# A GCN bias moved from VectorE into the matrix product, with the order lists of a four-layer GNN kernel written anew

## The chip, the cores and the metric

The kernel runs on 8 cores of one Trainium2 chip. The 64 graphs are shared out, 8 to a core, and every core runs the same program on its own graphs with the same weights. There is no traffic between cores. The metric is the device time of one execution in microseconds, that of the slowest core; lower is better.

## The reference

Each graph has 128 nodes with 256 features (`x`), a 128x128 matrix `adj` and a node mask. Four layers follow each other, each with a residual and a layer norm:

```python
x = _layernorm(x + hypergraph_net(x, adj, W1, b1, gamma, beta, W2, b2))
x = _layernorm(x + graph_attention(x, adj, W, a))
x = _layernorm(x + gcn(x, adj, W, b))
x = _layernorm(x + gated_attention(x, adj, mask, Wqk, Wv))
```

The change touches the third layer (numbered 2 in the code). There `A` is 1 where `adj` is nonzero or on the diagonal, `deg` the row sums of `A`, `dinv = deg ** -0.5`, and

```python
norm = dinv[:, None] * A * dinv[None, :]
out  = tanh(norm @ (x @ W) + b)
```

All is float32 and of float32 accuracy.

## The kernel before, in words

The 8 graphs of a core (`NGRAPH`) are 4 groups (`NG`) of 2 graphs (`G`). Each piece of work is a small function ("step") that is called with a group number: `agg:1` is step `agg` for group 1. Each engine has its own written list of steps (`PE_ORDER`, `DVE_ORDER`, `ACT_ORDER`, `POOL_ORDER`), which `run` calls in turn. Nothing reorders them at run time: an engine works through its list strictly, and a step waits on semaphores counted up by the steps of the other engines. PE is TensorE, DVE is VectorE, ACT is ScalarE, POOL is GpSimd.

Products come in two sorts. A plain float32 product leaves two MATMUL records for each product; a split one uses three float32r products of rounded high and low parts (`FT_hi`, `FT_lo`, `w_hi`, `w_lo`; `split_product`, L346), one record each. Each group owns two PSUM banks.

The steps that the change and the prediction touch:

- Head. `g_sum` (PE, L364) sums the rows of `g_part`, which `g_parts` (DVE, L600 and L603) makes from `raw_w2` and gamma when the load of `raw_w2` has landed; `W2_center` (DVE, L619) needs `g_sum`. `b_parts` and `b_sum` do the like with beta. `ha`, `hb` (PE, L346 or L352) are the two halves of the hidden layer of a group, `px` (L428) what comes before them, `px_low` (DVE, L699) makes `FT_lo` for `ha`. `HTB_of` (POOL, L1032) scales the incidence for `S_product` (PE, L405), `AT_of` (POOL, L1037) makes `A`. `ya`, `yb` (L473, L476) and `py` (L498) end layer 0. `wa_product` (L379) makes two extra weight columns, and `wa_cols` copies them.
- Layer 1 ends with `hp` (PE, L531), `h_exp` (ACT, L969), `v1_pos`, `v1` (DVE, L796, L803), `scale1` (POOL, a chain of four small operations) and `norm1` (graph 0 on DVE, L744, graph 1 on ACT, L987).
- Layer 2 for a group: `nx` (PE, L538) multiplies the features with `ATd`, `nx_copy` (ACT, L898) copies the result out of PSUM, `agg` (PE, L352) multiplies with `raw_gcn`, `agg_b` (DVE, L812) computes `ps * dinv + gcnb_row` into `V`, `tanh` (ACT, L973) runs over both graphs in place, `v2` (POOL, L1100) adds `X`, `v2_stat` (DVE, L725 and L729) takes the moments, then `scale2` (POOL) and `norm2` (DVE and ACT). `V` and `Y` are the halves of the buffer `VY`.
- Layer 3: `x3T` (PE, L504) and `z` (PE, L553) need `norm2`; `x3_high` (ACT, L902) and `x3_low` (DVE, L699) feed `u` and `v` (PE, L346), 6 float32r products for each graph; `z_of` (ACT) copies `z`, `uz` (DVE, L823), `wrows` (PE, L575), `w_max` (DVE, L829), `e_col` (ACT), `p_sum` (PE, L580), `p_of` (DVE), `v3` (DVE, L841 and moments), `scale3`, `norm3` and the store.

The lines of layer 2 that go away are these:

```python
T.scalar_tensor_tensor(V[:, g, q, :], graph_rows(g, q), dinv[:, g, q:q + 1], gcnb_row[:],
                       ALU.mult, ALU.add).then_inc(s_aggb, 1)
```

## Time and profile before

| | us |
|---|---|
| median of 3 runs | 105.12 |
| the runs | 104.62, 105.12, 105.87 |
| the profiled execution, its own time | 105.67 |
| its span, core 4, the slowest | 103.2 |
| spans of the other cores | 99.7 to 101.6 |

The span runs from the first to the last instruction of a core; 2.5 us of the time lie outside it. Of the span TensorE is busy 88%, VectorE 73%, ScalarE 55%, GpSimd 54%. The views below are of core 4. In a timeline row the first number is the start in us from the span's beginning, the second the time taken by all the instructions merged in the row, and the bracket holds the engine's idle time before it and what ended it.

### The profile page before, as it was taken

How to read it: one execution, taken by the hardware profiler on the slowest of the kernel's cores; microseconds unless marked ns; L12 is line 12 of the kernel's file. 1: busy time of each engine (PE TensorE's matmuls, PEld its weight loads, DVE VectorE, ACT ScalarE, POOL GpSimd, SP SyncE). 2: the span in 40 equal slices, each digit the busy share in tenths (PEclk: the TensorE clock that was granted, in tenths of full speed). 3: DMA queues.
4: the chain of work that ended last, by engine and by line, in shares of the span. 5: the costliest groups of instructions: out<-in, count | busy, mean ns of one | idle time of the engine just before them, and what ended most of it. 6: DMA issues, size and time to landing. Idle time of an engine off the chain costs nothing.

```text
span 103.2 us, 1896 instructions; the slowest of 8 cores (99.7 to 103.2 us)
## 1 busy us (share of the span) xinstructions
PE 90.8 (88%) x582; PEld 81.2 (79%) x582; DVE 75.1 (73%) x274; ACT 56.5 (55%) x142; POOL 55.9 (54%) x104
## 2 busy tenths in 40 slices
PE   5998982999999999899999999998899999999200
PEld 4788861989999999799896869887789889999200
DVE  1584709992477667972666979899689888999970
ACT  5016156008986761844939999995574763643020
POOL 2020000725959999999999622434979254134450
PEclk9999999999999999999999999999999999999965
DMA  2889998983000000000000000000000000004214
GB/s 79 122 211 111 238 267 141 190 287 100 0 0 0 0 0 10 0 0 0 0 10 0 0 0 0 3 0 0 0 0 0 6 0 0 0 6 102 102 61 142
DMA packets 5017, 5.64 MB, mean 55 GB/s; under 512 B 1168, under 2 KB 3728, under 8 KB 5008
## 3 DMA queue, kind: packets, MB, share of 16 engines
q1 hardware_dynamic: 5008, 5.52, 22.7%
q8 instruction: 5, 0.08, 0.3%
q14 instruction: 4, 0.03, 0.1%
HBM read 4.47 MB, written 1.05 MB: 54 GB/s over the span
## 4 chain that ended last, share of the span: by engine, by line
POOL 33%; DVE 19%; PE 12%; DMA 11%; ACT 10%; issue 7%; SPq 3%; POOLq 1%; DVEq 0%; ACTq 0%
DMA raw_w<-in_w_t 11%; POOL rstd L1080 6%; DVE bn L725 4%; POOL r_lo L1023 4%; POOL VY L1055 4%; POOL xb L1050 4%; PE ps L473 3%; PE ps L346 3%; POOL VY L1100 2%; DVE VY L841 2%; DVE X L744 2%; POOL vare L1076 2%; POOL dinv L1044 2%; ACT VY L973 2%; PE ps L389 2%
## 5 line engine op out<-in xcount | busy, mean ns | idle before, releaser
L987 ACT ACTIVATE X<-VY,nmr,rstd 128x256 f32<-128x256 f32 x15 | 9.0, 602 | 10.9 <-POOL nmr L1083 10.9
L1076 POOL TENSOR_TENSOR vare<-mv,eps 128x2 f32<-128x2 f32 x15 | 3.6, 237 | 16.6 <-DVE mv L729 16.6
L725 DVE BATCH_NORM_STATS2 bn<-VY 128x6 f32<-128x256 f32 x32 | 12.0, 414 | 0.4 <-POOL VY L1100 0.4
L1080 POOL TENSOR_TENSOR rstd<-vare,neg_half 128x2 f32<-128x2 f32 x15 | 10.5, 701 | 0.0
L922 ACT ACTIVATE r<-ps,b_sb 128x256 f32<-128x256 f32 x16 | 6.7, 473 | 6.7 <-PE ps L352 3.4
L744 DVE TENSOR_SCALAR X<-VY,mv,rstd 128x256 f32<-128x256 f32 x17 | 6.9, 407 | 3.7 <-POOL rstd L1080 3.0
L346 PE MATMUL ps<-wuv_hi,FT_hi 128*128 128x256 f32 x32 | 9.6, 299 | 0.0
L346 PE MATMUL ps<-wuv_hi,FT_lo 128*128 128x256 f32 x32 | 9.0, 281 | 0.0
L346 PE MATMUL ps<-wuv_lo,FT_hi 128*128 128x256 f32 x32 | 9.0, 281 | 0.0
L1032 POOL TENSOR_TENSOR HTB<-HT,Binv 128x256 f32<-128x256 f32 x2 | 1.2, 614 | 14.2 <-DVE Binv L659 14.2
L882 ACT ACTIVATE S<-ps 128x256 f32<-128x256 f32 x4 | 1.5, 384 | 12.8 <-PE ps L405 12.8
L352 PE MATMUL ps<-raw_gcn,FTP 128*128 128x256 f32 x32 | 7.8, 385 | 0.7 <-ACT FTP L898 0.7
L357 PE MATMUL ps<-ones 128*128 128x256 f32 x18 | 6.8, 535 | 1.2 <-DVE ones L590 1.2
L352 PE MATMUL ps<-raw_gat,FTP 128*128 128x258 f32 x32 | 7.6, 380 | 0.0
L346 PE MATMUL ps<-FT_hi,w_hi 128*128 128x256 f32 x24 | 7.6, 316 | 0.0
L476 PE MATMUL ps<-w_hi,r_hi 128*128 128x258 f32 x24 | 7.3, 303 | 0.0
L352 PEld LDWEIGHTS ps<-raw_gcn,FTP 128*128 128x128 f32 x32 | 5.8, 190 | 1.8 <-ACT FTP L898 1.1
L1100 POOL TENSOR_TENSOR VY<-VY,X 128x512 f32<-128x512 f32 x4 | 5.2, 1297 | 3.6 <-ACT VY L973 3.6
L476 PE MATMUL ps<-w_hi,r_lo 128*128 128x258 f32 x24 | 6.8, 283 | 0.0
L476 PE MATMUL ps<-w_lo,r_hi 128*128 128x258 f32 x24 | 6.8, 283 | 0.0
L346 PE MATMUL ps<-FT_lo,w_hi 128*128 128x256 f32 x24 | 6.8, 282 | 0.0
L346 PE MATMUL ps<-FT_hi,w_lo 128*128 128x256 f32 x24 | 6.7, 281 | 0.0
(144 smaller groups left out, 292.9 us busy)
## 6 DMA issues: line engine op xcount, KB each, us to landing
raw_w<-in_w_t SPq DMA_DIRECT2D x2, 512.0 KB, 9.3
out_x<-X SPq DMA_DIRECT2D x3, 256.0 KB, 2.6
adj_run<-in_adj_t SPq DMA_DIRECT2D x2, 256.0 KB, 7.3
...
```

Source lines behind the costliest of these rows:

```text
L346: last = mm(dst, left(s, k), right(w, k), start=k == 0 and n == 0, stop=k == KD - 1 and n == len(PARTS) - 1)
L352: last = mm(dst, left(k), right(k), start=k == 0, stop=k == KD - 1)
L357: mm(ps[:, SPARE, 0:D], ones[:, 0:N], ones[:], start=True, stop=True)
L476: last = mm(dst, R[s][:, g, k, q, :], W2[w][:, k, :], start=k == 0 and n == 0, stop=k == KH - 1 and n == len(PARTS) - 1)
L725: T.bn_stats(bn6[:, layer, g, q, :], V[:, g, q, :]).then_inc(s_bn[layer], 1)
L744: T.tensor_scalar(X[:, g, q, :], V[:, g, q, :], mv[:, layer, g, q, 0:1], rstd[:, layer, g, q:q + 1], ALU.subtract, ALU.mult).then_inc(s_xn ...
L922: last = A(r[:, g, m, :, :].rearrange("p q n -> p (q n)"), hidden_rows(g, m), ACT.Relu, bias=b1_sb[:, m:m + 1])
L987: A(X[:, g, q, :], V[:, g, q, :], ACT.Identity, scale=rstd[:, layer, g, q:q + 1], bias=nmr[:, layer, g, q:q + 1]).then_inc(s_xna[layer], 1)
L1023: P.tensor_tensor(R[1][:, g, back, :, :], r[:, g, back, :, :], R[0][:, g, back, :, :].bitcast(fp32), ALU.subtract).then_inc(s_rlo_b, 1)
L1076: P.tensor_tensor(vare[:, layer, g, :], mv[:, layer, g, :, 1], eps[:], ALU.add).then_inc(s_vare[layer], 1)
L1080: P.tensor_tensor(rstd[:, layer, g, :], vare[:, layer, g, :], neg_half[:, 0:G], ALU.pow).then_inc(s_rstd[layer], 1)
L1100: P.tensor_tensor(V[:, g, :, :], V[:, g, :, :], X[:, g, :, :], ALU.add).then_inc(s_v2, G)
```

## The change

The bias joins the accumulation in PSUM. Since `tanh(dinv * (P + b / dinv))` is wanted and `1 / dinv` is the root of the degree, `agg` adds to `P` the product of a column of degree roots and the row `b`. To keep float32 accuracy in a float32r product, both are split into a high and a low part, which gives three rows for each graph, and all 8 graphs lie in one set of 24 partitions, where each graph's left operand has zeros in the rows of the others. Thus `agg` gets one float32r product more for each graph (24 rows deep, 256 columns). `tanh` then reads PSUM itself, one graph at a time, with `dinv` as scale. `agg_b` is gone. New are `degree_roots` and `bias_rows` (DVE), one transpose at the end of `wa_product` (PE) and one masked copy in `wa_cols` (DVE). The bias is loaded into 24 partitions instead of 128. The buffers of the new operands are unused parts of `R`. All four order lists are written anew.

```diff
+        idle = [R[s][0:3 * NGRAPH, 0, :, :, :].rearrange("p k q n -> p (k q n)") for s in range(2)]
+        roots = idle[0].rearrange("p (j n) -> p j n", n=N)
+        bias_hi, bias_parts = idle[1][:, 0:D], idle[1][:, D:2 * D]
...
-            sp.dma_start(gcnb_row[:], gcn_b.unsqueeze(0).to_broadcast([N, D])).then_inc(l_gcnb, 16)
+            sp.dma_start(gcnb_row[:], gcn_b.unsqueeze(0).to_broadcast([3 * NGRAPH, D])).then_inc(l_gcnb, 16)
...
-                last.then_inc(s_wamm, 1)
+                pe.wait_ge(s_roots, 3)
+                nc.tensor.transpose(ps[0:3 * NGRAPH, SPARE, ROOTS:ROOTS + N],
+                                    root_parts[:].rearrange("p j c -> p (j c)").bitcast(fp32), ident[:]).then_inc(s_wamm, 1)
...
             def agg(g):
+                pe.wait_ge(l_gcn, 16)
+                pe.wait_ge(s_bias, 5)
                 pe.wait_ge(s_fthi[2], done(g))
-                pe.wait_ge(l_gcn, 16)
-                for q in range(G):
-                    plain_product(graph_rows(g, q), lambda k: FTP[:, g, k, q, :],
-                                  lambda k: raw_gcn[:, k, :]).then_inc(s_agg, 1)
+                for q in range(G):
+                    for k in range(KD):
+                        mm(graph_rows(g, q), FTP[:, g, k, q, :], raw_gcn[:, k, :], start=k == 0, stop=False)
+                    mm(graph_rows(g, q), root_rows(g * G + q), bias_parts, start=False, stop=True).then_inc(s_agg, 1)
...
                 T.tensor_copy(raw_gat[:, :, D:D + 2], cols).then_inc(s_wa, 1)
+                dve.wait_ge(s_bias, 1)
+                T.tensor_tensor(roots, ps[0:3 * NGRAPH, SPARE, ROOTS:ROOTS + N].unsqueeze(1).to_broadcast([3 * NGRAPH, NGRAPH, N]),
+                                own_rows[:].unsqueeze(2).to_broadcast([3 * NGRAPH, NGRAPH, N]), ALU.mult).then_inc(s_wa, 1)
+
+            def degree_roots():
+                dve.wait_ge(s_dinv, 1)
+                T.tensor_tensor(root[:], deg[:].rearrange("p g q -> p (g q)"), dinv[:].rearrange("p g q -> p (g q)"),
+                                ALU.mult).then_inc(s_roots, 1)
+                dve.wait_ge(s_roots, 1)
+                T.tensor_copy(root_parts[:, :, 0::2], root[:].unsqueeze(2).to_broadcast([N, NGRAPH, 2])).then_inc(s_roots, 1)
+                dve.wait_ge(s_roots, 2)
+                T.tensor_tensor(root_parts[:, :, 1], root[:], root_parts[:, :, 0].bitcast(fp32), ALU.subtract
+                                ).then_inc(s_roots, 1)
+
+            def bias_rows():
...
+                T.reduce_sum(own_rows[:], picked, AX.X).then_inc(s_bias, 1)
+                T.reduce_sum(low_row[:], picked[:, :, 2], AX.X).then_inc(s_bias, 1)
+                T.tensor_copy(bias_hi, gcnb_row[:]).then_inc(s_bias, 1)
...
+                T.scalar_tensor_tensor(bias_parts, gcnb_row[:], low_row[:, 0:1], bias_hi.bitcast(fp32), ALU.mult,
+                                       ALU.add).then_inc(s_bias, 1)
...
-            def agg_b(g):
-                dve.wait_ge(l_gcnb, 16)
-                dve.wait_ge(s_dinv, 1)
-                for q in range(G):
-                    dve.wait_ge(s_agg, each(g, q))
-                    T.scalar_tensor_tensor(V[:, g, q, :], graph_rows(g, q), dinv[:, g, q:q + 1], gcnb_row[:],
-                                           ALU.mult, ALU.add).then_inc(s_aggb, 1)
...
             def tanh(g):
-                act.wait_ge(s_aggb, done(g, G))
-                A(V[:, g, :, :], V[:, g, :, :], ACT.Tanh).then_inc(s_th, G)
+                for q in range(G):
+                    act.wait_ge(s_agg, each(g, q))
+                    A(V[:, g, q, :], graph_rows(g, q), ACT.Tanh, scale=dinv[:, g, q:q + 1]).then_inc(s_th, 1)
```

Of the order lists these two stretches of TensorE's show the kind of edit:

```diff
-    ha:0 px:1 hb:0 g_sum ha:1 ya:0 yb:0 S_product:2 b_sum hb:1 D_rows:2 S_product:3 ss:0 px:2 D_rows:3 qk_product
+    hb:0 ha:1 g_sum hb:1 S_product:2 ya:0 b_sum yb:0 D_rows:2 S_product:3 ss:0 px:2 qk_product ha:2 py:0 D_rows:3
...
-    agg:1 nx:2 agg:2 nx:3 z:0 x3T:0 agg:3 u:0 x3T:1 z:1 x3T:2 wrows:0 z:2 u:1 u:2 wrows:1 p_sum:0 v:0 p_sum:1
+    agg:1 nx:2 z:0 x3T:0 agg:2 nx:3 u:0 agg:3 wrows:0 x3T:1 z:1 v:0 u:1 x3T:2 p_sum:0 z:2 wrows:1 z:3 x3T:3 u:2
```

On VectorE, in the head, the rows stand so before (a row is one instruction, or several alike; from `PT_of:1`, then `W1_low`, the four of `g_parts`, `px_low:1`, the second half of the graphs' incidence, `W2_center`, `b_parts`):

```order
L679 TENSOR_TENSOR PT<-S,ps 128x256
L648 TENSOR_TENSOR w1_lo<-raw_w1,w1_hi 128x1024
L600 TENSOR_SCALAR g_part<-raw_w2,gamma_sb 128x256
L603 SCALAR_TENSOR_TENSOR g_part<-raw_w2,gamma_sb,g_part 128x256 x3
L699 TENSOR_TENSOR FT_lo<-ps,FT_hi 128x512
L654 TENSOR_SCALAR HT,Be<-adj_run 128x128 x2
L644 COPY HTB<-adj_run 128x4
L659 RECIPROCAL Binv<-Be 128x2
L619 SCALAR_TENSOR_TENSOR raw_w2c<-raw_w2,gamma_sb,ps 128x256 x4
```

And so now, on the same engine and place:

```order
L723 TENSOR_TENSOR PT<-S,ps 128x256
L692 TENSOR_TENSOR w1_lo<-raw_w1,w1_hi 128x1024
L743 TENSOR_TENSOR FT_lo<-ps,FT_hi 128x512
L617 TENSOR_SCALAR g_part<-raw_w2,gamma_sb 128x256
L620 SCALAR_TENSOR_TENSOR g_part<-raw_w2,gamma_sb,g_part 128x256 x3
L698 TENSOR_SCALAR HT,Be<-adj_run 128x128 x2
L688 COPY HTB<-adj_run 128x4
L698 TENSOR_SCALAR HT,Be<-adj_run 128x128 x2
L703 RECIPROCAL Binv<-Be 128x2
L636 SCALAR_TENSOR_TENSOR raw_w2c<-raw_w2,gamma_sb,ps 128x256 x4
```

`FT_lo` of group 1, which `ha:1` needs, moved ahead of `g_parts`, and the incidence of group 3 moved up between that of group 2 and `W2_center`; GpSimd's `AT_of:1` moved ahead of `HTB_of:2`.

On TensorE, in layer 2, the rows from `hp:3` on stand so before:

```order
L531 MATMUL ps<-VY,score 128x256 x2
L352 MATMUL ps<-raw_gcn,FTP 128x256 x4
L538 MATMUL ps<-ATd,X 128x128 x4
L352 MATMUL ps<-raw_gcn,FTP 128x256 x4
L538 MATMUL ps<-ATd,X 128x128 x4
L553 MATMUL ps<-X,adjTm 128x256 x2
L504 MATMUL ps<-ident,X 128x128 x4
L352 MATMUL ps<-raw_gcn,FTP 128x256 x4
```

And now, where `r_lo,r_hi` are the bias parts and the degree roots in their borrowed buffers:

```order
L546 MATMUL ps<-VY,score 128x256 x2
L563 MATMUL ps<-raw_gcn,FTP 128x256 x2
L564 MATMUL ps<-r_lo,r_hi 128x256
L563 MATMUL ps<-raw_gcn,FTP 128x256 x2
L564 MATMUL ps<-r_lo,r_hi 128x256
L553 MATMUL ps<-ATd,X 128x128 x4
L570 MATMUL ps<-X,adjTm 128x256 x2
L519 MATMUL ps<-ident,X 128x128 x4
L563 MATMUL ps<-raw_gcn,FTP 128x256 x2
L564 MATMUL ps<-r_lo,r_hi 128x256
```

Each graph's two products with `raw_gcn` are followed by a bias product, and `z:0` and `x3T:0` moved between `nx:2` and `agg:2`.

On ScalarE, from `norm1:1` on, before (`wh_scaled:3`, `nx_copy:1`, `h_exp:3`, `norm1:2`, `tanh:0`):

```order
L987 ACTIVATE X<-VY,nmr,rstd 128x256
L964 ACTIVATE VY<-ps,erec 128x256 x2
L898 ACTIVATE FTP<-ps 128x512
L969 ACTIVATE VY<-ps 128x256 x2
L987 ACTIVATE X<-VY,nmr,rstd 128x256
L973 ACTIVATE VY<-VY 128x512
```

And now:

```order
L1024 ACTIVATE X<-VY,nmr,rstd 128x256
L1010 ACTIVATE VY<-ps,dinv 128x256 x2
L1000 ACTIVATE VY<-ps,erec 128x256 x2
L934 ACTIVATE FTP<-ps 128x512
L944 ACTIVATE ATd<-AT,dinv 128x128 x2
L1005 ACTIVATE VY<-ps 128x256 x2
L1024 ACTIVATE X<-VY,nmr,rstd 128x256 x2
```

`tanh:0`, now two instructions, moved ahead of `wh_scaled:3`, and `ATd_of:3` moved down to stand ahead of `h_exp:3`.

## Rows read from the trace of the kernel before

**Rows 1.** The page: busy us, and slices of the span in tenths.

```profile
PE 90.8 (88%) x582; PEld 81.2 (79%) x582; DVE 75.1 (73%) x274; ACT 56.5 (55%) x142; POOL 55.9 (54%) x104
...
PE   5998982999999999899999999998899999999200
...
DVE  1584709992477667972666979899689888999970
...
PEclk9999999999999999999999999999999999999965
```

**Rows 2.** The cores: span, mean granted TensorE clock.

```profile
core 3: 101.6 us, clock 0.976
core 4: 103.2 us, clock 0.979
```

**Rows 3.** Waits of TensorE, 17 to 60 us: total, times, longest.

```profile
PE ps L364 <- DVE g_part L603: 2.3, 1, 2.3
PE ps L498 <- DVE VY L769: 0.5, 2, 0.3
```

**Rows 4.** Timeline of TensorE on core 3, 12 to 19 us.

```profile
13.98 1.89 PE L352 MATMUL ps<-FTP,raw_w 128*128 128x256 f32 x8
...
15.71 0.59 PE L364 MATMUL ps<-g_part,mean_sq 128*128 128x256 f32 x2
```

**Rows 5.** The chain that ended last: start, us, what.

```profile
3.77 11.55 DMA raw_w<-in_w_t
...
17.48 0.67 PE ps L364 x2
18.14 1.53 PE ps L346 x12
19.68 3.48 PE ps L473 x16
...
97.44 0.47 DVE VY L841
...
100.26 0.41 DVE X L744
```

**Rows 6.** Groups of instructions: busy us, mean ns of one.

```profile
L346 PE MATMUL ps<-wuv_hi,FT_lo 128*128 128x256 f32 x32 | 9.0, 281 | 0.0
...
L725 DVE BATCH_NORM_STATS2 bn<-VY 128x6 f32<-128x256 f32 x32 | 12.0, 414 | 0.4 <-POOL VY L1100 0.4
...
L812 DVE SCALAR_TENSOR_TENSOR VY<-ps,dinv,gcnb_row 128x256 f32<-128x256 f32 x8 | 3.5, 478 | 0.0
...
L964 ACT ACTIVATE VY<-ps,erec 128x256 f32<-128x256 f32 x8 | 3.4, 476 | 0.1
...
L973 ACT ACTIVATE VY<-VY 128x512 f32<-128x512 f32 x4 | 2.5, 623 | 0.4 <-DVE VY L812 0.4
```

**Rows 7.** Timeline of layer 2, 66 to 77 us.

```profile
71.33 1.27 POOL L1100 TENSOR_TENSOR VY<-VY,X 128x512 f32<-128x512 f32 x1 [1.30 <-ACT VY L973]
...
71.96 0.88 DVE L812 SCALAR_TENSOR_TENSOR VY<-ps,dinv,gcnb_row 128x256 f32<-128x256 f32 x2
...
72.56 1.99 PE L352 MATMUL ps<-raw_gcn,FTP 128*128 128x256 f32 x8 [0.69 <-ACT FTP L898]
```

**Rows 8.** Timeline of TensorE from 37 to 45 and from 92 us.

```profile
39.16 0.28 PE L476 MATMUL ps<-w_lo,r_hi 128*128 128x258 f32 x1
39.28 0.28 PE L476 MATMUL ps<-w_hi,r_lo 128*128 128x258 f32 x1
...
43.20 1.13 PE L498 MATMUL ps<-VY,PT 128*128 128x256 f32 x4 [0.30 <-DVE VY L769]
...
95.66 0.28 PE L346 MATMUL ps<-wuv_hi,FT_lo 128*128 128x256 f32 x1
```

**Rows 9.** Busy us of each engine in two stretches.

```profile
60.00:83.40 23.40, 22.67 (x133) 19.41 (x132) 20.24 (x75) 18.27 (x49) 13.04 (x32) 1.00 0.00 1
83.40:97.00 13.60, 12.65 (x105) 12.37 (x103) 13.09 (x50) 5.65 (x16) 4.32 (x15) 1.00 0.14 40
```

More of the change, by code:

```diff
@@ new lines @@
+    PT_first PT_of:1 W1_low px_low:1 g_parts HT_of:2 weights_of:1 HT_of:3 B_inv:2 W2_center b_parts B_inv:3 D_inv:2
+    r_high_b:1 PT_of:2 D_inv:3 h_var:0 px_low:2 b2_halved r_high_a:1 y_of:0 r_low_a:1 v0:0 PT_of:3 degrees mask_of:1
+    bias_rows r_high_a:2 norm0:0 r_low_a:2 h_var:1 r_high_b:2 degree_roots y_of:1 wa_cols px_low:3 v0:1 r_high_a:3
+    h_var:2 r_low_a:3 r_high_b:3 y_of:2 norm0:1 v0:2 h_var:3 e_mask:0 norm0:2 y_of:3 e_rec:0 v0:3 smask_cols
+    e_mask:1 v1_pos:0 norm0:3 e_rec:1 v1:0 e_mask:2 norm1:0 v1_pos:1 e_rec:2 v1:1 e_mask:3 v1_pos:2 e_rec:3 norm1:1
@@ L35 @@
+    e_exp:1 norm0:3 wh_cols:2 wh_scaled:1 x1_copy:3 score_of:2 h_exp:1 e_exp:2 norm1:0 wh_cols:3 wh_scaled:2
+    nx_copy:0 score_of:3 h_exp:2 e_exp:3 norm1:1 tanh:0 wh_scaled:3 nx_copy:1 ATd_of:3 h_exp:3 norm1:2 norm2:0
+    nx_copy:2 z_of:0 tanh:1 x3_high:0 norm1:3 tanh:2 nx_copy:3 norm2:1 tanh:3 x3_high:1 norm2:2 z_of:1 e_col:0
+    norm2:3 x3_high:2 z_of:2 x3_high:3 e_col:1 z_of:3 norm3:0 e_col:2 norm3:1 e_col:3 norm3:2
 """
 POOL_ORDER = """
-    identity AT_of:0 HTB_of:2 sq_sum:0 HTB_of:3 W2_low xb_of:0 h_rstd:0 sq_sum:1 deg_rsqrt xb_of:1 r_low_b:1
@@ L843, in v3 @@
                 statistics(3, g, s_v3)
-            run((const, g_parts, b_parts, W2_center, b2_halved, wa_cols, smask_cols, degrees, weights_of, W1_low, HT_of,
+            run((const, g_parts, b_parts, W2_center, b2_halved, wa_cols, degree_roots, bias_rows, smask_cols, degrees, weights_of, W1_low, HT_of,
                  B_inv, HTB_dve, D_inv,
                  PT_of, PT_first, px_scaled, mask_of, px_low, x3_low, r_high_a, r_high_b, r_low_a, norm0, norm1, norm2, norm3, h_var, y_of,
-                 v0, e_mask, e_rec, v1_pos, v1, agg_b, v2_stat, uz, w_max, p_of, v3), DVE_ORDER)
+                 v0, e_mask, e_rec, v1_pos, v1, v2_stat, uz, w_max, p_of, v3), DVE_ORDER)
         @block.scalar
```

67 lines of the change are left out of this document (37 added, 30 removed).

## The prediction, made before the changed kernel had run

> **What bounds the kernel now.** I read the page first. TensorE is busy 88% of the span, with nines from slice 7 to 37, and VectorE 73%, with nines from slice 26 on [rows 1]. Busy time alone doesn't say whether TensorE is full, since its records overlap: twelve float32r products in a row take 1.53 us, 0.127 us each, and sixteen records of the plain sort 3.48 us, 0.218 us each [rows 5], though one float32r record lasts 0.281 us [rows 6]. What counts is the distance of starts, and where a record begins less than 0.16 us before the end of the one ahead, TensorE waited (two steps that follow without a wait overlap by 0.16 us: 13.98 + 1.89 less 15.71 [rows 4]). By that measure TensorE is full from 17.5 us to the last product of `v:3`, at 95.66 [rows 8], but for a few short waits. Second, the chain of waits: it comes from the load of `raw_w2` (11.55 us), through `g_parts`, to `g_sum` at 17.48, then along TensorE [rows 5]. Third, the waits: the largest on TensorE after the start is those 2.3 us at `g_sum` [rows 3]. Core 3 has none there: its `g_sum` follows `hb:0` at once, at 15.71 [rows 4]. So core 4 is slowest, 103.2 against 101.6 us [rows 2], because its `raw_w2` came late, 1.8 us at `g_sum` alone. Last, the end: VectorE is busy 13.09 of the 13.60 us up to 97.0 [rows 9], its last `v3` starts for graph 1 at 97.44 and the last norm at 100.26 [rows 5]. So there are two bounds in a row, TensorE's list and, from about 83 us, VectorE's.
>
> **The change part by part**, on core 4.
>
> *Head, +1.55.* `ha:1` now stands ahead of `g_sum`, and its `px_low:1` ahead of `g_parts`, both inside the wait for `raw_w2`. `ha:1` is the row of 1.53 us [rows 5], the wait 2.3 [rows 3], so it fits wholly and comes off what follows `g_sum`. `g_sum` itself stays at 17.48.
>
> *New waits in the head, -0.5.* `AT_of:1` (GpSimd) now runs ahead of `HTB_of:2`, and two more HT instructions stand ahead of `W2_center` on VectorE. `S_product:2` has `hb:1` (some 1.5 us) between itself and `g_sum`, so about 0.25 of this shows. `b_sum` now comes right after `ya:0`, so that the four instructions of `b_parts` must be done about 0.8 us earlier than `yb:0` allowed before. I take 0.25 for it; ends are 0 and 1.0 for both together.
>
> *Layer 0, +0.65.* `py:1` started 0.46 us late (idle 0.30 plus the missing overlap of 0.16 [rows 8]) and by [rows 3] there is a second such wait, 0.2 idle, so 0.4, at `py:3`. I take all of the first and half of the second. The new list puts `wa_product` and `ya:2` ahead of `py:1` and gives VectorE more time. Ends 0 and 0.8: GpSimd is the dense engine there, and its work is the same.
>
> *Bias preparation, -0.2.* The transpose is two records of TensorE, 0.11 us each by start. On VectorE come `degree_roots` (three tiny), `bias_rows` (five small) and the masked copy of 24x1024, the dear one: four times the columns of `agg_b`, whose starts lie 0.40 us apart, gives at most 1.6 us. All lies between 30 and 42 us, where VectorE is half idle (digits 4 to 7 there [rows 1]). Its cost is `ha:3`, which waits for `wa_cols` whole; with `ha:3` now later in the list I take nothing, end 0.8.
>
> *Bias products, -1.0.* Eight float32r products of 256 columns at 0.127 each [rows 5], all on a full TensorE. No row shows one of 24 rows depth; the lower end is 0.9, by 0.12 between starts, the upper the plain price, two records of 0.218, or 3.5 in all. I take the float32r price, since operand type and columns are those of that row. By the record's own duration, 0.281 [rows 6], it would be 2.2 us: the Trainium skill (Trainium Kernel Development and Optimization, Performance Expectations) calls matmul busy time a bad metric because matmuls are pipelined, and the rows agree, twelve records of 0.281 fitting in 1.53 us.
>
> *Layer 2, +0.85, then -0.45.* `agg:2` stood right behind `nx:2` and waited for `nx_copy:2`: 0.69 idle plus 0.16, 0.85 us [rows 7]. `z:0` and `x3T:0`, 1.3 us of work, now fill it. They need `norm2:0` sooner. The path there was `agg_b` 0.88, `tanh` 0.62, `v2` 1.27, the moments, `scale2`, and `tanh:0` was so late that GpSimd sat 1.30 us idle before `v2:0` [rows 7]. Now `tanh` reads PSUM for graph 0 while TensorE does graph 1, and ends about 0.5 us after `agg` instead of 1.6. So `norm2:0` comes at about 71.0 and `nx:2` ends there: it just fits. Two waits take its place: `hp:3` behind `wh_scaled:3`, which is behind `tanh:0` on ScalarE (0.1 to 0.2), and `nx:3` behind `norm1:3`, which is behind `tanh:1` and `x3_high:0` (0.3). Ends 0 and 1.4.
>
> *ScalarE's price.* Four activations of 0.623 become eight of 128x256 out of PSUM with a scale column. The nearest row is `wh_scaled`, 0.476 [rows 6]; a pair takes 0.85 with its overlap, so each `tanh` is 0.23 longer, 0.9 in all. ScalarE is busy 18.3 of 23.4 us in this stretch [rows 9], so it hides, but for the -0.45 above. The Trainium skill (ScalarE: Activation LUTs, What ACT_TABLE_LOAD costs) states 186 ns + 0.833 ns an element for each ACTIVATE and some 93 ns more for each pointer operand; by its figures an estimate for the new one is 492 ns, and the trace's `wh_scaled` agrees.
>
> *VectorE, +0.4.* `agg_b` goes: 8 of 0.478, 0.40 apart, 3.2 us [rows 6]. They lay between 68 and 81 us, where VectorE had 3.2 us of idle in 23.4 [rows 9], and so pushed the moments and `x3_low` back. At the end VectorE trails TensorE: `v3:3` starts 1.1 us after the last product ended. Between 83.4 and 97.0 the new list gives it 12.0 instead of 13.1 us, as `v2_stat:3` (0.96: two of 0.414 [rows 6] and two gathers) comes before. Of this 1.1, TensorE's lead takes most, and the trailing falls by 0.4. Ends 0 and 1.0.
>
> The sum is 1.55 - 0.5 + 0.65 - 0.2 - 1.0 + 0.85 - 0.45 + 0.4 = 1.3 us. The tail from `v3:3` on, about 6 us with the store, keeps its form. Against the profiled execution 105.67 becomes 104.4; it lies 0.55 above the median, so I predict **103.8** for the median.
>
> **The rivals.**
>
> 1. *The gain hangs on the late load.* On a core like core 3 `g_sum` doesn't wait, so the 1.55 isn't there; instead TensorE's head moves up by an estimated 0.8 at most (`warm:8` is gone, two plain records of 0.218, and `S_product:1` runs before `D_rows:0` and not after it), and `g_parts` then waits for `px_low:1`. That leaves about 0.5, or 104.6. For it: seven of eight cores show it. Against: the slowest core sets the time, and it was the late one.
> 2. *VectorE's freed time shows whole.* If VectorE were the bound from 60 us on (busy 33.3 of 37.0 us [rows 9]) the 3.2 us would come back less what TensorE adds: 1.55 - 0.5 + 3.2 - 1.2 - 0.5 = 2.5, or 102.6. Against: TensorE has as few gaps.
> 3. *ScalarE becomes the bound in layer 1 to 2.* `tanh:0` (0.85) and `ATd_of:3` (0.6) now stand ahead of `h_exp:3`, which releases VectorE's `v1_pos:3`, `v1:3` and so `scale1:3`, `nx:3`. If no slack takes it, 1.45 comes off where the sum has 0.45: gain 0.3, or 104.8.
> 4. *Slower: bias products at the plain price.* If a float32r product in the middle of a plain float32 accumulation costs as a plain one, 0.436, eight cost 3.5 instead of 1.0 on the full engine: 1.3 - 2.5 = -1.2, or 106.3. It decides from 0.29 us for each. For it: no row shows the two sorts alternating in one accumulation. Against: float32r after plain float32 starts early in the rows (`ha` after `g_sum`).
>
> **How the numbers follow.** A measurement of this kernel can tell about 1%, 1.05 us. The forecast has a chance of 0.52, and in 0.42 of it the gain is over 1.05; rival 2 has 0.13, rival 1 0.17, rival 3 0.08, rival 4 with its like 0.10. So faster 0.55, same 0.32 (0.10 of the forecast, rivals 1 and 3, less a little), slower 0.13. The range takes in rivals 1 to 3 and the bounds of the small terms: 102.3 to 105.7; only rival 4's middle lies outside.
>
> **What the profile would show.** Head: on a core with a late `raw_w2`, `ha:1` before `g_sum` and a shorter wait there, at most 2 us. Bias: eight records of a 24-row product, 0.12 to 0.13 between starts. `agg:2`: no wait behind `nx:2`. GpSimd: `v2:0` starts with under 0.7 us between it and the end of `agg:0`. End: `v3:3` at about 95.7 on such a core. It is wrong if `b_sum` or `S_product:2` waits over 1 us, if `z:0` waits for `norm2:0`, or if VectorE shows new gaps in front of `norm1:3` or `norm2:3`, which stand ahead of ready work in its list.

## The result: 107.03 us, slower by 2.3%

The changed kernel took 107.03 us (median of 4 runs, 106.87 to 108.33), the kernel before 104.87 on the same chip (4 runs, 104.41 to 105.87): a ratio of 1.0228 [1.0169, 1.0287]. Forecast were 103.8 and, for the slowest case with a name, 106.3. Measured again on another chip the ratio was 1.0172 [1.0139, 1.0205]. Both intervals lie above 1, so the change is slower; whether by more or by less than 2% they leave open. A time in this document is the median of all runs and a ratio that of the fast runs alone, in which neither half of the chip lags at a lower clock, so the two need not divide out; of the first full-depth kernel below only two runs of five were fast.

First the page of the changed kernel. The profiled execution took 108.33 us, its span on core 7 was 106.2.

```profile
PE 94.8 (89%) x589; PEld 83.0 (78%) x589; DVE 73.9 (70%) x275; ACT 57.2 (54%) x146; POOL 56.8 (53%) x104
...
PE   5938999999999999998999999999999999999300
```

Against [rows 1] TensorE has 4.0 us more of busy time with seven records more (eight bias products and a transpose, less two warming records), and the span grew by 3. VectorE has 1.2 less. So what VectorE gave away didn't show, and TensorE took more than the forecast's 1.0. Next the cores, against [rows 2]:

```profile
core 0: 104.1 us, clock 0.971
...
core 2: 103.7 us, clock 0.973
...
core 7: 106.2 us, clock 0.974
```

Core 7 is late by itself: its VectorE waits 4.6 us for the load of `adj_run`, and its first `px:1` product starts at 14.8 us against 11.6 to 12.5 on the others. The other seven cores have 103.7 to 104.1, where the kernel before had 99.7 to 101.6 and one core of 103.2. So the loss is on every core. To place it, the starts of four steps were read on each core, and the median over the eight cores is taken of each distance: from the first product of `px:1` to `ss:0` (head), from there to `nx:0` (layer 0 and the way into layer 1), from there to the last `u` or `v` product, from there to the end. All in us:

| kernel | px:1 to ss:0 | ss:0 to nx:0 | nx:0 to last u/v | to the end |
|---|---|---|---|---|
| before | 11.10 | 37.38 | 32.26 | 7.98 |
| after | 11.74 | 37.50 | 34.66 | 7.93 |
| before, second chip | 11.29 | 37.38 | 32.22 | 7.99 |
| after, second chip | 11.75 | 37.50 | 34.68 | 8.72 |

Together the four distances grew by 3.1 us, and nearly four fifths of that, 2.40 us, lie between `nx:0` and the last `u` or `v` product. (The time grew by 2.2 us only; it is that of the slowest core, and holds the start up to `px:1` too.) There stand the bias products. This is TensorE's timeline on core 7 in the first `agg` of the stretch and what follows (start, duration, what):

```profile
66.08 1.03 PE L563 MATMUL ps<-raw_gcn,FTP 128*128 128x256 f32 x4
67.03 0.38 PE L564 MATMUL ps<-r_lo,r_hi 24*128 24x256 f32 x1
67.34 1.13 PE L563 MATMUL ps<-raw_gcn,FTP 128*128 128x256 f32 x4
68.40 0.38 PE L564 MATMUL ps<-r_lo,r_hi 24*128 24x256 f32 x1
68.71 1.16 PE L553 MATMUL ps<-ATd,X 128*128 128x128 f32 x8
```

L563 is the product with `raw_gcn`, four records for each graph, L564 the bias product. The `agg` runs from 66.08 to the next step's 68.71, 2.63 us. In the trace of before, on core 4, the same step runs from 65.41 to 67.17, 1.76 us:

```profile
65.41 1.89 PE L352 MATMUL ps<-raw_gcn,FTP 128*128 128x256 f32 x8
67.17 1.13 PE L538 MATMUL ps<-ATd,X 128*128 128x128 f32 x8
```

That is 0.87 more for two bias products, 0.43 each, where the forecast had 0.127 from [rows 5] and named 0.436 as the price of its slower rival. The same moment with the weight loads (PEld) beside the products:

```profile
66.51 0.19 PEld L563 LDWEIGHTS ps<-raw_gcn,FTP 128*128 128x128 f32 x1
67.03 0.18 PEld L564 LDWEIGHTS ps<-r_lo,r_hi 24*128 24x128 f32 x1 [0.33 <-issue]
67.03 0.38 PE L564 MATMUL ps<-r_lo,r_hi 24*128 24x256 f32 x1
67.34 0.73 PEld L563 LDWEIGHTS ps<-raw_gcn,FTP 128*128 128x128 f32 x4
```

A load of the full 128 rows starts while the product ahead of it still runs. The load of 24 rows doesn't: the weight path stands idle for 0.33 us, and load and product begin together at 67.03, 0.31 after the last L563 started (66.72). The next L563 again begins with its load, 0.31 later, and the one after that starts another 0.32 later (67.66), where 0.22 is usual between two L563. From the last L563 ahead of the bias product to the second one behind it 0.94 us pass, and 0.43 would pass without it: 0.51 in all. The 0.43 above is less, as it counts only up to the start of the next step, and 0.1 of the delay of the second product falls after that. The waits of the stretch from 60 to 97 us have it eight times, as "issue", which means that no other engine was waited for (us in total, times, longest):

```profile
POOL VY L1137 <- ACT VY L1010: 5.1, 4, 2.3
PEld ps L564 <- issue: 2.7, 8, 0.3
DVE bn L769 <- POOL VY L1137: 2.5, 3, 1.2
...
ACT VY L1010 <- PE ps L564: 1.6, 3, 0.9
```

Read from below, the other rows say that `tanh` (L1010) waits for the bias product, GpSimd's `v2` for `tanh`, and VectorE's moments for `v2`. The windows say the same of VectorE, against [rows 9] (columns: TensorE, weight loads, VectorE, ScalarE, GpSimd, clock, DMA):

```profile
60.00:83.40 23.40, 23.34 (x123) 17.67 (x121) 16.58 (x65) 17.60 (x49) 12.28 (x32) 1.00 0.00 0
83.40:97.00 13.60, 13.60 (x109) 13.15 (x108) 11.16 (x40) 6.62 (x16) 4.61 (x12) 1.00 0.06 21
```

VectorE's 19.41 and 13.09 us became 16.58 and 11.16; TensorE has no idle time worth the name, at a full granted clock. The wait of 0.69 us in `agg:2` [rows 7] is gone, as forecast, with `z:0` and `x3T:0` in its place.

The head lost 0.64 us at the median core. Core 0, 12 to 17 us:

```profile
13.35 0.60 ACT L926 ACTIVATE FT_hi<-ps 128x512 fp32r<-128x512 f32 x1
13.98 0.69 DVE L743 TENSOR_TENSOR FT_lo<-ps,FT_hi 128x512 fp32r<-128x512 f32 x1 [1.32 <-ACT FT_hi L926]
...
14.59 0.34 DVE L617 TENSOR_SCALAR g_part<-raw_w,gamma_sb 128x256 f32<-128x256 f32 x1
...
14.96 1.53 DVE L620 SCALAR_TENSOR_TENSOR g_part<-raw_w,gamma_sb,g_part 128x256 f32<-128x256 f32 x3
...
16.64 0.67 PE L377 MATMUL ps<-g_part,mean_sq 128*128 128x256 f32 x2 [0.16 <-DVE g_part L620]
```

`g_parts` stands behind `px_low:1` (L743), which waits 1.32 us for ScalarE's `px_high:1`, itself behind `r_a:0`. So `g_sum` waits with `ha:1` already run: 0.16 idle and the missing overlap of 0.16. `S_product:2` has 0.15 idle and the same overlap. The same 70 TensorE records lie between `px:1` and `ss:0` in both kernels, and these two waits, 0.63 together, are as long as the difference of the medians. But seven of the cores of before have 10.9 to 11.3 us; against the shortest of them the changed kernel has 0.8 more, and the rest of that isn't placed.

### The profile page after: what moved, and what is told of

Its sections match the earlier page's. It is cut to its first block, busy times and chain, and to the rows that moved or that the text cites. A ratio compares the mean times of both kernels' runs of the same rounds, so it can differ in the third digit from the quotient of the medians.

```text
span 106.2 us, 1908 instructions; the slowest of 8 cores (103.7 to 106.2 us)
## 1 busy us (share of the span) xinstructions
PE 94.8 (89%) x589; PEld 83.0 (78%) x589; DVE 73.9 (70%) x275; ACT 57.2 (54%) x146; POOL 56.8 (53%) x104
## 3 DMA queue, kind: packets, MB, share of 16 engines
HBM read 4.37 MB, written 1.05 MB: 51 GB/s over the span
## 4 chain that ended last, share of the span: by engine, by line
PE 38%; POOL 26%; DVE 18%; DMA 5%; ACT 5%; issue 4%; POOLq 1%; DVEq 0%; ACTq 0%
PE ps L563 7%; PE ps L365 7%; DMA adj_run<-in_adj_t 5%; POOL xb L1087 5%; PE ps L553 4%; PE ps L546 4%; POOL VY L1092 4%; DVE VY L877 3%; DVE bn L769 3%; POOL r_lo L1060 3%; POOL rstd L1117 3%; PE ps L519 2%; PE ps L564 2%; POOL dinv L1081 2%; POOL w_lo L1056 2%
## 5 line engine op out<-in xcount | busy, mean ns | idle before, releaser
L1117 POOL TENSOR_TENSOR rstd<-vare,neg_half 128x2 f32<-128x2 f32 x15 | 11.3, 751 | 0.0
L1074 POOL TENSOR_SCALAR_AFFINE_SELECT AT<-HT 128x512 f32<-128x512 f32 x2 | 1.3, 634 | 18.0 <-DVE HT L698 18.0
L563 PE MATMUL ps<-raw_gcn,FTP 128*128 128x256 f32 x32 | 8.6, 392 | 0.0
L743 DVE TENSOR_TENSOR FT_lo<-ps,FT_hi 128x512 fp32r<-128x512 f32 x7 | 4.8, 683 | 3.9 <-ACT FT_hi L926 2.3
L370 PE MATMUL ps<-ones 128*128 128x256 f32 x16 | 6.0, 531 | 1.2 <-DVE ones L607 1.2
```

The source lines that it names most:

```text
L370: mm(ps[:, SPARE, 0:D], ones[:, 0:N], ones[:], start=True, stop=True)
L563: mm(graph_rows(g, q), FTP[:, g, k, q, :], raw_gcn[:, k, :], start=k == 0, stop=False)
L1117: P.tensor_tensor(rstd[:, layer, g, :], vare[:, layer, g, :], neg_half[:, 0:G], ALU.pow).then_inc(s_rstd[layer], 1)
```

## The experiments

Each batch ran on one chip with the kernel before beside it (106.13, 105.78, 105.74 and 105.40 us there). "Full depth" is the case of a bias product with zeros in rows 24 to 127, "head" the distance from `px:1` to `ss:0`, "the stretch" that from `nx:0` to the last `u` or `v` product, both as medians over the cores of the profiled execution. From 60 to 94 us the mean granted clock was 1.00 on every core of every profile, so the stretch can be compared throughout. From 12 to 24 us it was so too, but for the profiles of the first four experiments: there all cores but two had 0.85 to 0.94, the plain records of full depth started 0.265 us apart in place of 0.217 (first full-depth kernel, core 0), and the heads were 12.1 to 12.7 us. These heads are left out.

### What makes a bias product dear

**Without them.** The eight bias products are left out, so the output lacks GCN's bias; all else is the changed kernel.

```diff
-                        mm(graph_rows(g, q), FTP[:, g, k, q, :], raw_gcn[:, k, :], start=k == 0, stop=False)
-                    mm(graph_rows(g, q), root_rows(g * G + q), bias_parts, start=False, stop=True).then_inc(s_agg, 1)
+                        last = mm(graph_rows(g, q), FTP[:, g, k, q, :], raw_gcn[:, k, :], start=k == 0, stop=k == KD - 1)
+                    last.then_inc(s_agg, 1)
```

> The changed kernel without the eight bias products (the GCN bias is left out of the sum; everything that prepares it stays). In the changed kernel's trace each agg takes 2.63 us by starts where it took 1.76 before, so each product seems to cost 0.43 us on a full TensorE. Theory A (TensorE is the bound and the products cost 0.43 each, wherever the reason lies): 8 x 0.43 = 3.4 us off TensorE, less what other waits give back, so 2.2 to 3.0 us faster than the changed kernel, 104.0 to 104.9, level with before. Theory B (the order lists or tanh are what costs, the products would be hidden anyway): under 1 us faster, 106 or more.

Measured: 105.74 us, ratio 0.9953 [0.9915, 0.9992]; the stretch 32.03 us, 2.63 less than with the products. So they are the whole loss there (2.40), and the ratio is level with before, as theory A had it.

**Full depth.** The two operands are taken over all 128 partitions, zeroed at the start.

```diff
+        DEEP = 128
+        deep = [R[s][0:DEEP, 0, :, :, :].rearrange("p k q n -> p (k q n)") for s in range(2)]
+        deep_roots, deep_bias = deep[0].rearrange("p (j n) -> p j n", n=N), deep[1][:, D:2 * D]
...
-            return roots[:, j, :]
+            return deep_roots[:, j, :]
...
-                    mm(graph_rows(g, q), root_rows(g * G + q), bias_parts, start=False, stop=True).then_inc(s_agg, 1)
+                    mm(graph_rows(g, q), root_rows(g * G + q), deep_bias, start=False, stop=True).then_inc(s_agg, 1)
...
+                T.memset(deep[0].bitcast(fp32), 0.0)
+                T.memset(deep_bias.bitcast(fp32), 0.0)
```

> The changed kernel with the same eight products over all 128 rows: both operands are filled up with zeros (two memsets at the very start). Type float32r, columns, place and count stay. Theory A1 (a product of 24 rows can't have its weights loaded under the running product, and neither can the one behind it): starts 0.12 to 0.22 apart again, so 1.6 to 2.5 us faster than the changed kernel, about 104.8 to 105.4. Theory A2 (the switch from plain float32 to float32r and back within one accumulation costs): nothing changes, 107.0, the products keep 0.43.

Measured: 105.12 us, ratio 0.9861 [0.9735, 0.9988]; the stretch 32.03 us. This is TensorE in the second `agg` on core 0 of this kernel, run again on the next chip as below:

```profile
68.45 1.03 PE L566 MATMUL ps<-raw_gcn,FTP 128*128 128x256 f32 x4
69.13 0.47 PE L567 MATMUL ps<-r_lo,r_hi 128*128 128x256 f32 x1
69.44 1.03 PE L566 MATMUL ps<-raw_gcn,FTP 128*128 128x256 f32 x4
70.11 0.47 PE L567 MATMUL ps<-r_lo,r_hi 128*128 128x256 f32 x1
70.42 1.05 PE L556 MATMUL ps<-ATd,X 128*128 128x128 f32 x8
```

The `agg` is 1.97 us (68.45 to 70.42) in place of 2.63. Without bias products it is 1.72 (`nobias`, core 0), so one of them costs 0.12 to 0.13 here. Five times the rows of operand, all but 24 of them zeros, make it about four times cheaper: not its type or its size costs, but that it has another depth than its neighbours. The weight loads of the same moment are ahead of their products again, that of the bias product (69.10 for 69.13) and the next one (69.32 for 69.44):

```profile
68.33 0.74 PEld L566 LDWEIGHTS ps<-raw_gcn,FTP 128*128 128x128 f32 x4
69.10 0.19 PEld L567 LDWEIGHTS ps<-r_lo,r_hi 128*128 128x128 f32 x1
69.32 0.74 PEld L566 LDWEIGHTS ps<-raw_gcn,FTP 128*128 128x128 f32 x4
```

**32 rows**, the same edit with `DEEP = 32`.

> The same with 32 rows, filled up with zeros from 24. Tells whether it is the 24 rows that fill no block of 32, or any depth under 128. If only the odd depth costs: as deep128. If anything under the full array costs: as the changed kernel, 107.0.

Measured: 107.95 us, ratio 1.0152 [1.0074, 1.0231]; the stretch 34.67 us, that of 24 rows. So it isn't that 24 rows fill no block of 32.

**24 rows, plain float32**, in place of float32r, to tell the change of type from that of depth.

```diff
-                    mm(graph_rows(g, q), root_rows(g * G + q), bias_parts, start=False, stop=True).then_inc(s_agg, 1)
+                    mm(graph_rows(g, q), root_rows(g * G + q).bitcast(fp32), bias_parts.bitcast(fp32), start=False, stop=True).then_inc(s_agg, 1)
```

> The changed kernel with the 24-row products in plain float32 (two records each) and no switch of type. Theory A2 (switch of type): they cost two records of 0.218 and no more, 0.43, so the time stays at 107.0 or falls a little. Theory A1 (depth): the two records and the one behind them are each loaded without overlap, 0.31 apart, so 0.7 to 0.8 for each product, 2 to 3 us slower than the changed kernel, 109 to 110.

Measured: 110.78 us, ratio 1.0402 [1.0295, 1.0510]; the stretch 37.17 us. The type of the neighbours doesn't mend it, and the time rises as theory A1 had it. TensorE in the second `agg`, core 0:

```profile
68.58 1.03 PE L563 MATMUL ps<-raw_gcn,FTP 128*128 128x256 f32 x4
69.53 0.69 PE L564 MATMUL ps<-r_lo,r_hi 24*128 24x256 f32 x2
70.16 1.13 PE L563 MATMUL ps<-raw_gcn,FTP 128*128 128x256 f32 x4
```

The second record of each product adds 0.31, 2.5 us for eight. Its load isn't late, though: it starts 0.11 behind the first (69.64), while the load of the L563 behind the product begins only with its product at 70.16.

**64 rows**, `DEEP = 64`, beside the next.

> As deep128, but the bias products are filled up with zero rows to 64 rows and not to 128. Theory A1: anything under the full 128 rows costs the same, so 0.31 us ahead of each and behind each, 34.7 us from nx:0 to the last u or v product, ratio 1.015 to 1.023. Rival: the cost falls with the depth left empty (half the array): 33.3 us, ratio 1.005.

Measured: 107.81 us, ratio 1.0199 [1.0149, 1.0250]; the stretch 34.69 us. Half the rows cost the same as a fifth of them, as theory A1 had it.

**In pairs.** Still 24 rows, but the two bias products of a step come first and next to each other, so that the depth changes twice in an `agg` and not four times.

```diff
                 for q in range(G):
+                    mm(graph_rows(g, q), root_rows(g * G + q), bias_parts, start=True, stop=False)
+                for q in range(G):
                     for k in range(KD):
-                        mm(graph_rows(g, q), FTP[:, g, k, q, :], raw_gcn[:, k, :], start=k == 0, stop=False)
-                    mm(graph_rows(g, q), root_rows(g * G + q), bias_parts, start=False, stop=True).then_inc(s_agg, 1)
+                        last = mm(graph_rows(g, q), FTP[:, g, k, q, :], raw_gcn[:, k, :], start=False, stop=k == KD - 1)
+                    last.then_inc(s_agg, 1)
```

> The changed kernel, 24 rows as it is, but the two bias products of an agg come first, one behind the other, and the 16 full-depth products follow: the number of steps from full depth to 24 rows and back is halved, the number of products is the same. Theory A1 (a product under 128 rows can neither have its own weights loaded under the running product nor let the next one's be loaded under it, whatever the neighbour): three distances of 0.31 us a group of two in place of four, so the second small product starts 0.31 behind the first and an agg takes 2.4 us by starts instead of 2.63; from nx:0 to the last u or v product 34.0 us at the median core (34.66 in the changed kernel), ratio to the kernel before 1.016. Rival A2 (what costs is the step from one depth to the other, and two products of the same small depth follow each other as full ones do): 0.12 between the two, an agg 2.2 us, 33.4, ratio 1.01.

Measured: 106.18 us, ratio 1.0055 [1.0022, 1.0088]; the stretch 33.35 us, where the two theories gave 34.0 and 33.4. Core 0, TensorE and its weight loads:

```profile
67.99 0.81 PE L546 MATMUL ps<-VY,score 128*128 128x256 f32 x3
68.21 0.19 PEld L546 LDWEIGHTS ps<-VY,score 128*128 128x128 f32 x1
68.73 0.29 PEld L562 LDWEIGHTS ps<-r_lo,r_hi 24*128 24x128 f32 x2 [0.33 <-issue]
68.73 0.50 PE L562 MATMUL ps<-r_lo,r_hi 24*128 24x256 f32 x2
69.16 0.30 PEld L565 LDWEIGHTS ps<-raw_gcn,FTP 128*128 128x128 f32 x2
69.16 0.48 PE L565 MATMUL ps<-raw_gcn,FTP 128*128 128x256 f32 x1
...
70.99 1.05 PE L553 MATMUL ps<-ATd,X 128*128 128x128 f32 x8
```

Two loads fit into 0.29 us: the second begins 0.11 after the first, under the running product of 24 rows. So my first theory falls in one point. I had it that no product under 128 rows lets a load pass, whatever its neighbour. A load of the same depth passes; what costs is **the step from one depth to another and back**. The two products start 0.22 us apart and not 0.12, and the first full one 0.21 behind the second and not 0.31, so my sum for the rival had its terms wrong and its total right: the `agg` takes 2.26 us (68.73 to 70.99), where it had 2.2.

The stretch says the same. With half as many steps of depth the loss over full depth halves, 1.32 us in place of 2.63. And from the starts one visit to 24 rows and back costs the same in three kernels, beyond what its records would take at full depth: 0.51 - 0.12 for the single product, 0.63 - 0.25 for the pair, 0.82 - 0.43 for the two plain records of one product, 0.38 to 0.39 us each time.

### What the rest of the change is worth

**Full depth again**, as reference of a batch on another chip.

> The 128-row products again, beside the next three on one chip. Expected 1.0 to 1.8% under the kernel before, as the first time; it is what the next three are held against.

Measured: 105.28 us, ratio 0.9955 [0.9918, 0.9991], less of a gain than expected; head 11.74, the stretch 32.03.

**The lists of before with the new arithmetic.** The kernel before, `agg_b` out, `tanh` from PSUM with `dinv` as scale, and eight full-depth products whose operands are zeros; the preparation of the bias is left out, so the output lacks GCN's bias.

```diff
-                act.wait_ge(s_aggb, done(g, G))
-                A(V[:, g, :, :], V[:, g, :, :], ACT.Tanh).then_inc(s_th, G)
+                for q in range(G):
+                    act.wait_ge(s_agg, each(g, q))
+                    A(V[:, g, q, :], graph_rows(g, q), ACT.Tanh, scale=dinv[:, g, q:q + 1]).then_inc(s_th, 1)
```

> The kernel before with its own four order lists, agg_b taken out, tanh straight from PSUM and eight 128-row products with operands set to zero once (the bias is left out of the result, and so is its preparation). It tells what the arithmetic brings without the new lists. TensorE pays 8 x 0.125 = 1.0 us. Theory P (TensorE is the bound, lists as they were leave the 0.85 us wait of agg:2): 0.3 to 1.0 us slower than the kernel before. Theory V (the 3.2 us freed on VectorE come back by themselves): 0.5 to 1.5 us faster than before, and then the new lists bring little.

Measured: 106.72 us, ratio 1.0056 [1.0016, 1.0097]; the stretch 33.03 us. By itself the arithmetic costs 0.8 us there against 32.26, even at full depth: taking 3.2 us off VectorE brings 0.2 at most while TensorE gets 1.0 more. That is theory P. Its waits on TensorE from 60 to 94 us, core 0:

```profile
PE ps L551 <- ACT FTP L897: 0.7, 1, 0.7
```

That is the wait in `agg:2` of [rows 7]. The new order of steps is what removes it, and is worth 1.0 us in the stretch (33.03 to 32.03).

**The head's orders back**, on full-depth products: `g_parts` ahead of `px_low:1` on VectorE, `g_sum` ahead of `ha:1` on TensorE. Of the order lists only the parts that change are shown, here and in the next one.

```diff
-px_low:1 g_parts HT_of:2
+g_parts px_low:1 HT_of:2
...
-hb:0 ha:1 g_sum hb:1
+hb:0 g_sum ha:1 hb:1
```

> The kernel with 128-row products, and in the head one pair put back as before: g_parts ahead of px_low:1 on VectorE, g_sum ahead of ha:1 on TensorE. Theory H1 (in the changed kernel g_parts stands behind px_low:1, which waits 1.3 us for px_high:1 though raw_w2 has landed, so g_sum comes some 1.8 us late on seven of eight cores, and HT, W2_center and all behind it too): ss:0 comes 0.3 to 0.7 us sooner and the whole is 0.3 to 0.7% faster than with 128 rows alone. Theory H2 (TensorE is full anyway from ha:0 on, and which of ha:1 and g_sum comes first doesn't matter): within 0.2%. My forecast had the new order gain 1.5 us on a core with a late load; there this edit would be slower.

Measured: 105.14 us, ratio 0.9890 [0.9847, 0.9934]; head 11.84, the stretch 32.03. The ratio is 0.65% under that of full depth alone, as H1 had it, but `ss:0` didn't come sooner: the head is 0.1 longer. So the gain, if it is one, isn't where H1 looked for it.

**GpSimd's order in the head back**, on full-depth products.

```diff
-identity AT_of:0 AT_of:1 HTB_of:2 HTB_of:3 sq_sum:0
+identity AT_of:0 HTB_of:2 sq_sum:0 HTB_of:3 AT_of:1
```

> The kernel with 128-row products, and GpSimd's list in the head as before: HTB_of:2, sq_sum:0, HTB_of:3 ahead of AT_of:1. S_product:2 then needn't wait 0.64 us for AT_of:1; in the changed kernel it started 0.15 us after TensorE was free, plus the usual overlap of 0.16. Theory: 0.2 to 0.4 us faster if that wait is on the path; nothing if b_sum or ss:0 takes it up.

Measured: 105.66 us, ratio 1.0001 [0.9967, 1.0035]; head 12.48. Worse than with `AT_of:1` early (0.9955, head 11.74), against the expectation. On core 0 TensorE now waits 0.6 us for `HTB` ahead of an incidence product, where full depth alone has 0.2; GpSimd's `VY` of layer 0 waits 3.2 us, where the kernel with `g_sum` first has 0.7.

**Both orders back.**

> deep128 with both orders of the head changed back: g_parts ahead of px_low:1 on VectorE and g_sum ahead of ha:1 on TensorE, and on GpSimd HTB_of:2, sq_sum:0, HTB_of:3 ahead of AT_of:1 as before. gsum_first took the wait ahead of g_sum down and its own g_sum still waited 0.2 us; at_late lost time at hb:1 and ahead of px:1. If what is left in gsum_first is the wait of S_product:2 for HTB_of:2, both gains 0.2 to 0.3 us over it: ratio 0.986. If GpSimd's order only moves the wait on to VY of layer 0 (3.2 us ahead of VY in at_late against 0.7), it is as gsum_first or slower: 0.989 to 0.995.

Measured: 105.96 us, ratio 1.0017 [0.9982, 1.0051]; head 12.65. Slower than either end of the expectation. TensorE's wait for GpSimd's `HTB` (L1074) ahead of an incidence product isn't shortened but becomes its largest in the head (core 0, 12 to 26 us; the first row is that of the weight load before it):

```profile
PEld ps L423 <- issue: 1.1, 1, 1.1
PE ps L423 <- POOL HTB L1074: 0.9, 1, 0.9
```

**The head with `g_sum` first, once more**, beside `both`.

> gsum_first once more beside both on one chip: the full-depth bias products, with g_parts ahead of px_low:1 and g_sum ahead of ha:1 as in the kernel before. It was 0.9890 [0.9847, 0.9934] of the kernel before. Expected 0.986 to 0.993, layer 2 to 3 (nx:0 to the last u or v) 32.03 us, head (g_sum to ss:0) 8.5 us. If it were no version of its own but chance between chips, it would come out within 0.002 of 1.

Measured: 104.63 us, ratio 0.9906 [0.9872, 0.9940]; head 12.01, the stretch 32.04.

### Four kernels on one chip

The prediction's head term was open still, since the kernel before had been profiled on one chip only.

> The kernel before, unchanged, as a run of its own, so that its trace and those of the changed kernel and of gsum_first come from one chip (the chips of the experiments read 105.7 to 106.1 us for it and the first one 104.9). Theory H1 (nothing but layers 2 to 3 differs, and the rest of the distances between chips is in when the loads land): ss:0 at the same place as in the runs beside it within 0.3 us, 32.26 us from nx:0 to the last u or v product, ratio 1.000 within 0.004. Rival H2 (gsum_first's 1% comes from the head): its ss:0 0.7 us or more later than gsum_first's.

Measured: 105.57 us, ratio 1.0037 [1.0006, 1.0067] to itself; the stretch 32.22. So a ratio within 0.4% of 1 tells nothing here, interval or not.

> The changed kernel, unchanged, on the same chip. By the theory of the switch of depth 34.66 us from nx:0 to the last u or v product, ratio 1.018 to 1.026. The head's part is read from g_sum to ss:0 and from the first px product to ss:0, median over the cores: H1 says ss:0 0.3 us later than the kernel before, with px:1 at the same time, from the two short waits ahead of g_sum and of S_product:2; the prediction's head term would have it 1.0 us or more earlier on a core whose raw_w2 lands late.

Measured: 107.22 us, ratio 1.0172 [1.0139, 1.0205]. Its distances stand in the table above. The end, 8.72 us, is 0.8 longer than in the first profile of this kernel; I don't explain it, but the end is taken up again below.

> gsum_first (full-depth bias products, g_parts ahead of px_low:1, g_sum ahead of ha:1) on the same chip, for the place of its 1%. H1: nx:0 to the last product 32.03 us, 0.23 less than before, ss:0 as before, so that only 0.2 to 0.3 us of the 1.0 would be seen at the median core, and the rest is in the spread between the cores (the slowest one is nearer to the median). H2: ss:0 0.7 us earlier than before. Ratio 0.987 to 0.993.

Measured: 104.82 us, ratio 0.9949 [0.9915, 0.9982], outside what was expected; 11.86, 37.52, 32.06 and 8.28 us in the four distances.

> deep128 a third time, on the same chip as the three others, against the spread of its first two (0.9861 and 0.9955 of the kernel before). Expected 0.993 to 0.997, as the run with the narrower interval had it; g_sum to ss:0 7.4 us, px to ss:0 0.3 us longer than gsum_first; nx:0 to the last product 32.03 us.

Measured: 104.62 us, ratio 0.9932 [0.9899, 0.9965]; 11.74, 37.52, 32.04 and 8.10 us. The head is 0.12 shorter than with `g_sum` first, where 0.3 longer was expected.

`ss:0` came at 24.25 (before), 23.77 (after), 24.14 and 23.58 us in the order of the four, not within the 0.3 us of theory H1, but `px:1` came at 12.85, 12.02, 12.33 and 11.84: how late the first loads land differs by more than the head's work does. From `px:1` to `ss:0` the changed kernel has 11.7 to 11.9 us on the eight cores, the kernel before 10.9 to 12.0, the one with `g_sum` first 11.0 to 12.7. The cause of that spread is `raw_w2`: the two cores with `g_sum` first whose `g_parts` hardly waits for it (0.2 us or less) have 11.0. Core 7 of that kernel (12 to 20 us) had:

```profile
DVE g_part L622 <- DMA raw_w<-in_w_t: 2.3, 1, 2.3
...
PE ps L380 <- DVE g_part L625: 1.3, 1, 1.3
```

In the two profiles of the changed kernel none of the 16 cores waits for that load, though on one it landed 2.0 us behind the first `px:1` product, as late as on core 7 above. So the new head costs 0.45 to 0.64 us at the median core and takes up such a delay whole. Which order is better doesn't come out: here both lie within each other's intervals, and `g_sum` first was ahead on one chip (0.9890 for 0.9955) and behind on this one (0.9949 for 0.9932). Of the 0.5 to 1.4% by which full-depth products beat the kernel before, 0.2 us is seen in the stretch of the bias products; where the rest lies I can't say from medians over cores, as the head and `ss:0` to `nx:0` are no shorter. Rival H2 of the expectation, `ss:0` 0.7 us earlier than before, isn't borne out: it was 0.1.

**The best version** is the change with its bias products at full depth: three runs at 0.9861, 0.9955 and 0.9932, all intervals under 1; with `g_sum` first three more, 0.9890, 0.9906, 0.9949. All are gains of under 2%, and 0.9955 and 0.9949 are hardly outside the 0.4% that the kernel before differs from itself.

## Why the prediction was wrong

**The step that failed** is *Bias products, -1.0*. It cost 3.4 us by starts (8 of 0.43), 2.63 of them seen in the time of the stretch. The forecast took the price of [rows 5] "since operand type and columns are those of that row" and left the third property, the depth, which it had just said no row shows. The upper end it gave, 3.5, was the right number, but the range didn't hold it. Rival 4 had this price with a chance of 0.10 and another mechanism, the alternation of float32r and plain float32. At full depth the two alternate and a product costs its 0.12; the mechanism was wrong, the price and place right. The Trainium skill (TensorEngine Tiling (Array Packing), Tiling Modes, Key Properties) says that changing the tiling mode drains TensorE, and lists 128, 64 and 32 rows as modes. The traces fit it, at 0.38 us for a step in and back, and the same for 24, 32 and 64 rows; that the engine drains at these products they don't show by itself. The prediction should have had it as a rival. Counted to the second full product behind it (0.31 + 0.31 + 0.32 us for three starts in place of two of 0.22), a bias product comes to 0.51.

**Why the whole loss is 2.4 and not 3.4 us in that stretch.** The kernel before waits too. Counted as the prediction counts (idle time and missing overlap), its TensorE has 1.4 us of waits in the stretch, 0.85 of them the one in `agg:2`, and the changed kernel has 0.25 (core 0 of each). So its work grew by some 3.5 us and its waits shrank by 1.1. Without any bias product the new lists leave 1.3 us of waits, with full-depth products 0.5:

```profile
PE ps L553 <- DVE X L788: 0.3, 1, 0.3
PE ps L592 <- DVE wcol L859: 0.2, 1, 0.2
```

These two rows of the kernel without them, with the missing overlap beside them, are the larger part; with full-depth products TensorE has no such row at all. So the first 0.8 to 1.0 us of bias products are free, which is all that they cost at full depth, and the rest goes on the path.

**Head, +1.55 and -0.5.** The sum was made for core 4 and its late `raw_w2`. There `px:1` to `ss:0` took 13.7 us (12.3 to 26.0), and the changed kernel has 11.7 to 11.9 on every core of both profiles. None of these had a load as late as that one, 3.0 us behind `px:1`; `g_parts` now starts 2.3 to 2.4 behind it, so it would wait some 0.6 to 0.7 more, an estimate, and the head would be about 12.4 us. By that estimate such a core gains 1.3, and the forecast had 1.05: close, for the case it was made for. But one core of 16 in two profiles of before was that late, and after the change another core was slowest for another load. At the median core -0.64 was measured. "`g_sum` itself stays at 17.48" was bound to that one draw. Rival 1 saw this (chance 0.17), and it expected +0.5. That sum isn't wholly in the -0.45 to -0.64, as the dropped `warm:8` stood ahead of `px:1`. From the start of the span `ss:0` came 0.30 later on one chip and 0.48 earlier on the other, with the landing of the loads in it, so rival 1's size stays open. What it left out is that `px_low:1` itself waits 1.3 us, for ScalarE.

**Layer 0, +0.65, and bias preparation, -0.2.** Measured -0.12 for both together, which is what the transpose costs: TensorE has 249 records there for 248, the new one 0.11 us by start (one, where the forecast had two). The waits of `py` for VectorE were 0.5 us in the kernel before on this chip too, then 0.3 in the changed one (core 0, 24 to 61 us, one row of each kernel):

```profile
PE ps L498 <- DVE VY L769: 0.5, 2, 0.3
```

```profile
PE ps L513 <- DVE VY L813: 0.3, 1, 0.3
```

The wait of `py:1` at 41.3 us went and one of 0.34 came at a later `py`, at 47.5, in its place. I read this as a stage that the chain through VectorE and GpSimd sets, in which the order of TensorE's steps only chooses where the slack is seen; no run here lightened that chain, so it isn't shown. The forecast had written the other side of it down ("GpSimd is the dense engine there, and its work is the same") and still counted 0.65.

**Layer 2, +0.85 and -0.45.** Right in mechanism and nearly in size: the wait went, and the lists brought 1.0 us by `old_lists`. But one of the marks missed. GpSimd was to sit under 0.7 us before `v2:0`; it sat 2.34 behind `tanh`. The bias products explain 0.5 of that at most, since without them it still waits 1.9 there (longest of the row, `nobias`, core 0, 60 to 80 us):

```profile
POOL VY L1137 <- ACT VY L1010: 2.4, 3, 1.9
```

GpSimd's new list has `v2:0` ahead of `scale1:2` and not behind it, which leaves it less to do before `v2:0`; whether that is the rest, no run tested.

**ScalarE.** Right. The new `tanh` takes 478 ns, the 476 of the nearest row [rows 6]:

```profile
L1010 ACT ACTIVATE VY<-ps,dinv 128x256 f32<-128x256 f32 x8 | 3.7, 478 | 1.6 <-PE ps L564 1.6
```

The estimate from the figures of the Trainium skill (ScalarE: Activation LUTs, What ACT_TABLE_LOAD costs) was 492 ns, and this trace agrees within 3%. Rival 3 didn't come.

**VectorE, +0.4.** Measured 0.05: 7.98 us from the last product to the end became 7.93. VectorE had 1.9 us less to do in the last window (11.16 for 13.09), and the distance from the last product to the end didn't shrink. Over all profiles it rather grew: 7.98, 7.99 and 8.10 us in the three with the old lists, 8.02 to 8.72 in fourteen of the fifteen with the new ones. So nothing of this term is seen. Why the end didn't shrink no run looked for, and it stays open. Rival 2, all of its time showing, is refuted by `old_lists`, slower with `agg_b` gone.
